# Deformable sampling: transposes and products in batches of 16, products in tiles of 32 tokens, y distances on ScalarE

### What does this kernel compute?

```python
px = loc_x * Wp - 0.5
py = loc_y * Hp - 0.5
x0 = jnp.floor(px)
y0 = jnp.floor(py)
wx = px - x0
wy = py - y0
...
v = ((1 - wy) * (1 - wx))[..., None] * gather(y0i, x0i) + ((1 - wy) * wx)[..., None] * gather(y0i, x0i + 1) + (wy * (1 - wx))[..., None] * gather(y0i + 1, x0i) + (wy * wx)[..., None] * gather(y0i + 1, x0i + 1)
out = (v * mask[..., None]).sum(4)
```

### What was edited?

Transposes are issued for a batch of two units (16), then products for the two units before (16). Each product becomes four matmuls, each with the weights of 32 tokens as its 128 x 32 stationary matrix and all 88 columns moving, into its own 32 output partitions. The weights get four buffers instead of three, their transposed copies four instead of two. The y distances leave GpSimd: ScalarE computes |row - y| with one Abs activation for each of the four strip rows, with the row as its bias. From the second token tile on y distances, hats and masked hats are made for a tile at a time instead of half a tile. The transposes and projections of finished token tiles are placed ahead of a batch of products.

```diff
--- before.py
+++ after.py
@@ -603,7 +603,10 @@
 PIECES = 2
 PP = HPT // PIECES
 OPENING = 2 * UP
-TURN_AT = 5
+TURN_AT = 4
+BATCH = 2
+WBUF, TBUF = 4, 2 * BATCH
+MT_COLS = 32
 
 
 def conv_layer(nc, x, loads, mats, late, split, vecs, rows, cst, following):
@@ -662,11 +665,11 @@
 
         located = Located(ph, om, cst)
         hx = ph.sb("hx", [P, 2, HPT, W])
-        hd = ph.sb("hd", [P, 2, HPT, STRIP])
-        hy = ph.sb("hy", [P, 2, HPT, STRIP])
+        hd = ph.sb("hd", [P, 2, 2 * HPT, STRIP])
+        hy = ph.sb("hy", [P, 2, 2 * HPT, STRIP])
         pick = ph.sb("pick", [P, 2, HPT, NS])
-        wgt = ph.sb("wgt", [P, 3, UP, STRIP, W])
-        wgt_t = ph.sb("wgt_t", [P, 2, UP, P])
+        wgt = ph.sb("wgt", [P, WBUF, UP, STRIP, W])
+        wgt_t = ph.sb("wgt_t", [P, TBUF, UP, P])
         picked = ph.sb("picked", [P, HPT, GC, NS])
         core = ph.sb("core", [P, NT, C])
         core_t = ph.sb("core_t", [P, BP, W])
@@ -676,10 +679,10 @@
 
         assert SC + W <= CH // BP
         spare = [val[u][:, 0:BP, SC:SC + W] for u in range(2)]
-        names = ("dx_ready", "abs_ready", "hx_ready", "dy_ready", "dabs_ready", "hd_ready", "hy_ready", "pick_ready",
+        names = ("dx_ready", "abs_ready", "hx_ready", "dabs_ready", "hd_ready", "hy_ready", "pick_ready",
                  "wgt_ready", "flipped", "evacuated", "val_ready", "picked_ready", "group_ready", "normed",
                  "core_flipped", "core_evacuated", "mixed_ready", "added")
-        (dx_ready, abs_ready, hx_ready, dy_ready, dabs_ready, hd_ready, hy_ready, pick_ready,
+        (dx_ready, abs_ready, hx_ready, dabs_ready, hd_ready, hy_ready, pick_ready,
          wgt_ready, flipped, evacuated, val_ready, picked_ready, group_ready, normed,
          core_flipped, core_evacuated, mixed_ready, added) = (ph.sem(s) for s in names)
         w_high, w_low = split.high, split.low
@@ -699,6 +702,15 @@
 
         def piece_of_hx(i, piece):
             return hx[:, i % 2, after_opening(i, piece):(piece + 1) * PP]
+
+        HALVES = [(0, 1), (1, 2)] + [(2 * t, 2 * t + 2) for t in range(1, NT)]
+
+        def rows_of_halves(j):
+
+            first, end = HALVES[j]
+            t = first // 2
+            at, num = first % 2 * HPT, (end - first) * HPT
+            return t, slice(at, at + num), [om[:, t, axis * GP + at:axis * GP + at + num] for axis in (1, 2)]
 
         def part(i):
 
@@ -760,38 +772,32 @@
                 keep_busy(pe, banks[:, 3, 0:2 * P], cst[:, 0:2 * P], 5)
                 offsets(range(NT // 2, NT))
 
-                def turn(n, p):
-
-                    if p == 0:
-                        pe.wait_ge(wgt_ready, n + 1)
-                        if n < 2:
-
-                            pe.wait_ge(om_read, 4 * n + 3)
-                        else:
-                            pe.wait_ge(evacuated, n - 1)
-                    last = pe.transpose(flip[n % 2][:, p, :], wgt[:, n % 3, p].rearrange("t r x -> t (r x)"), const(cst, "ident"))
-                    if p == UP - 1:
-                        last.then_inc(flipped, 1)
-
-                def product_of(n, p):
-
-                    if p == 0:
-                        if n == 0:
-                            pe.wait_ge(om_read, NT)
-                            pe.wait_ge(edges, 2)
-                        pe.wait_ge(evacuated, n + 1)
-                        if n >= 2:
-                            pe.wait_ge(picked_ready, n - 1)
-                        if n in turn_core:
-                            flip_core(turn_core[n], n % 2)
-                        if n in mix_core:
-                            project_core(mix_core[n], n % 2)
-                    g = (n % TU * UP + p) // PT
-                    last = pe.matmul(val[n % 2][:, p, 0:SC], wgt_t[:, n % 2, p, :], vs[:, g].rearrange("p c k -> p (c k)"), start=True, stop=True)
-                    if p == UP - 1:
-                        last.then_inc(val_ready, 1)
+                def turn(n):
+                    pe.wait_ge(wgt_ready, n + 1)
+                    if n < 2:
+                        pe.wait_ge(om_read, 4 * n + 3)
+                    else:
+                        pe.wait_ge(evacuated, n - 1)
+                    for p in range(UP):
+                        last = pe.transpose(flip[n % 2][:, p, :], wgt[:, n % WBUF, p].rearrange("t r x -> t (r x)"), const(cst, "ident"))
+                    last.then_inc(flipped, 1)
+
+                def product_of(n):
+                    if n == 0:
+                        pe.wait_ge(om_read, NT)
+                        pe.wait_ge(edges, 2)
+                    pe.wait_ge(evacuated, n + 1)
+                    if n >= 2:
+                        pe.wait_ge(picked_ready, n - 1)
+                    for p in range(UP):
+                        g = (n % TU * UP + p) // PT
+                        for a in range(0, P, MT_COLS):
+                            last = pe.matmul(val[n % 2][a:a + MT_COLS, p, 0:SC], wgt_t[:, n % TBUF, p, a:a + MT_COLS], vs[:, g].rearrange("p c k -> p (c k)"), start=True, stop=True)
+                    last.then_inc(val_ready, 1)
 
                 def flip_core(t, s):
+                    if t:
+                        pe.wait_ge(added, t)
                     if t in Located.TILES[0]:
                         pe.wait_ge(normed, 2 * (t + 1))
                     else:
@@ -803,12 +809,20 @@
                     pe.matmul(spare[s], weight(mats, "L0_out_w"), core_t[:, :, :], start=True, stop=True).then_inc(mixed_ready, 1)
 
 
-                for n in range(units + 2):
-                    for p in range(UP):
-                        if n < units:
-                            turn(n, p)
-                        if n >= 2:
-                            product_of(n - 2, p)
+                for b in range(0, units + BATCH, BATCH):
+                    if b < units:
+                        for n in range(b, b + BATCH):
+                            turn(n)
+                    if b:
+                        for n in range(b - BATCH, b):
+                            if n in turn_core:
+                                pe.wait_ge(picked_ready, n - 1)
+                                flip_core(turn_core[n], n % 2)
+                            if n in mix_core:
+                                pe.wait_ge(picked_ready, n - 1)
+                                project_core(mix_core[n], n % 2)
+                        for n in range(b - BATCH, b):
+                            product_of(n)
                 pe.wait_ge(added, CH // TILE)
                 nextnorm.centre(pe, 0)
                 keep_busy(pe, banks[:, 1, :], idle_w, 3)
@@ -866,18 +880,22 @@
                     act.wait_ge(abs_ready, i * PIECES + piece + 1)
                     act.activation(d, d, ACT.Relu, scale=-1.0, bias=1.0).then_inc(hx_ready, 1)
 
-                def hat_y(i):
-                    d = hd[:, i % 2]
-                    act.wait_ge(dy_ready, i + 1)
-                    act.activation(d, d, ACT.Abs).then_inc(dabs_ready, 1)
-                    act.wait_ge(dabs_ready, i + 1)
+                def hat_y(j):
+                    t, some, (py, _) = rows_of_halves(j)
+                    d = hd[:, t % 2, some]
+                    act.wait_ge(located.row_ready, part(2 * t))
+                    if t >= 2:
+                        act.wait_ge(hy_ready, t)
+                    for r in range(STRIP):
+                        act.activation(d[:, :, r], py, ACT.Abs, scale=-1.0, bias=const(cst, "iota_r", r, 1)).then_inc(dabs_ready, 1)
+                    act.wait_ge(dabs_ready, (j + 1) * STRIP)
                     act.activation(d, d, ACT.Relu, scale=-1.0, bias=1.0).then_inc(hd_ready, 1)
 
                 def evacuate(n):
                     act.wait_ge(flipped, n + 1)
-                    if n >= 2:
-                        act.wait_ge(val_ready, n - 1)
-                    act.activation(wgt_t[:, n % 2], flip[n % 2], ACT.Copy).then_inc(evacuated, 1)
+                    if n >= TBUF:
+                        act.wait_ge(val_ready, n - TBUF + 1)
+                    act.activation(wgt_t[:, n % TBUF], flip[n % 2], ACT.Copy).then_inc(evacuated, 1)
 
                 def high_weights(m):
                     act.wait_ge(loads.late, 2 * 16)
@@ -905,8 +923,8 @@
                     i, u = n // HU, n % HU
                     evacuate(n)
                     if i + 1 < 2 * NT:
-                        if u == 2:
-                            hat_y(i + 1)
+                        if u == 2 and (i == 0 or i % 2):
+                            hat_y(1 if i == 0 else (i + 1) // 2 + 1)
                         elif 2 < u < 3 + 2 * PIECES:
                             (size_x if u % 2 else hat_x)(i + 1, (u - 3) // 2)
                     if n in others:
@@ -925,40 +943,35 @@
                 for k, grid in enumerate(("grid_x", "grid_y")):
                     pool.tensor_tensor(base[:, k], row(rows, "L0_offmask_b", k * GP, GP), const(cst, grid, 0, GP), ALU.add).then_inc(base_ready, 1)
 
```

(35 more changed lines are left out.)

### What did one profiled run look like?

How to read it: one execution, slowest core, us unless ns; L and a number is a source line. 1 busy time by engine, 2 the same in 40 slices (tenths; PEclk the granted TensorE clock), 3 DMA queues, 4 the chain that set the end, 5 groups by cost and what they waited for, 6 DMA issues and landing times. The chain is left out here.

```text
span 615.8 us, 15590 instructions; the slowest of 8 cores (611.0 to 615.8 us)
## 1 busy us (share of the span) xinstructions
PE 566.2 (92%) x5704; PEld 510.9 (83%) x5704; DVE 464.2 (75%) x652; ACT 369.8 (60%) x516; POOL 364.2 (59%) x224
## 2 busy tenths in 40 slices
PE   8979999999999999999999999988999766888876
PEld 7549999999999999999999999965787444566565
DVE  2768999999999999879888887756762685163645
ACT  3787677569657657756765774454665633363255
POOL 1059999999999999999999998210101322002010
PEclk8989999999999999999999999999999998799999
DMA  8100000000000000000000000065000000071000
GB/s 232 54 0 1 3 2 1 2 2 2 3 2 1 1 2 3 1 1 3 2 1 3 2 2 2 1 209 202 0 2 18 2 5 4 1 266 78 2 2 18
DMA packets 2521, 17.44 MB, mean 28 GB/s; under 512 B 784, under 2 KB 1168, under 8 KB 1936
## 3 DMA queue, kind: packets, MB, share of 16 engines
q1 hardware_dynamic: 2448, 16.45, 8.1%
HBM read 16.19 MB, written 0.26 MB: 27 GB/s over the span
## 5 line engine op out<-in xcount | busy, mean ns | idle before, releaser
L790 PE MATMUL l_banks<-l_vs,l_wgt_t 128*128 128x88 f32 x2304 | 345.3, 259 | 0.7 <-DVE l_picked L1051 0.4
L790 PEld LDWEIGHTS l_banks<-l_vs,l_wgt_t 128*128 128x128 f32 x2304 | 343.5, 191 | 1.8 <-issue 1.6
L950 POOL TENSOR_TENSOR l_wgt<-l_hx,l_hy 128x1024 f32<-128x1024 f32 x144 | 313.8, 2201 | 16.8 <-PE l_banks L772 12.2
L772 PE MATMUL l_banks<-cst,l_wgt 128*128 128x128 f32 x1152 | 311.6, 273 | 1.0 <-ACT l_wgt_t L880 1.0
L880 ACT ACTIVATE l_wgt_t<-l_banks 128x1024 f32<-128x1024 f32 x144 | 147.4, 1024 | 113.2 <-PE l_banks L790 111.2
L772 PEld LDWEIGHTS l_banks<-cst,l_wgt 128*128 128x128 f32 x1152 | 202.6, 176 | 1.8 <-issue 1.8
L1051 DVE TENSOR_TENSOR l_picked<-l_banks,l_pick 128x704 f32<-128x704 f32 x144 | 127.2, 884 | 29.7 <-PE l_banks L790 28.8
L1057 DVE TENSOR_REDUCE l_core<-l_picked 128x8 f32<-128x792 f32 x128 | 123.4, 965 | 0.0
L1019 DVE TENSOR_TENSOR l_hx<-l_om,cst 128x1152 f32<-128x1152 f32 (+1 forms) x32 | 48.1, 1505 | 0.0
L862 ACT ACTIVATE l_hx<-l_hx 128x1152 f32<-128x1152 f32 (+1 forms) x32 | 36.7, 1147 | 5.0 <-DVE l_hx L1019 4.5
L867 ACT ACTIVATE l_hx<-l_hx 128x1152 f32<-128x1152 f32 (+1 forms) x32 | 36.6, 1144 | 0.2
(11 more groups left out here) (419 smaller groups left out, 793.5 us busy)
## 6 DMA issues: line engine op xcount, KB each, us to landing
bands<-in_bands SPq DMA_DIRECT2D x1, 6144.0 KB, 21.6
conv<-in_conv SPq DMA_DIRECT2D x1, 4096.0 KB, 17.5
late<-in_late SPq DMA_DIRECT2D x1, 2496.0 KB, 14.1
conv<-in_conv SPq DMA_DIRECT2D x1, 1024.0 KB, 6.3
x<-in_x SPq DMA_DIRECT2D x2, 256.0 KB, 4.4
cst<-in_cst SPq DMA_DIRECT2D x1, 374.5 KB, 7.7
early<-in_early SPq DMA_DIRECT2D x1, 344.0 KB, 6.1
rows<-in_rows SPq DMA_DIRECT2D x1, 344.0 KB, 6.6
```

What stands on the lines that cost most here:

```text
L772: last = pe.transpose(flip[n % 2][:, p, :], wgt[:, n % 3, p].rearrange("t r x -> t (r x)"), const(cst, "ident"))
L790: last = pe.matmul(val[n % 2][:, p, 0:SC], wgt_t[:, n % 2, p, :], vs[:, g].rearrange("p c k -> p (c k)"), start=True, stop=True)
L950: pool.tensor_tensor(wgt[:, n % 3], hx[:, i % 2, u * UP:(u + 1) * UP, :].unsqueeze(2).broadcast_to([P, UP, STRIP, W]), hy[:, i % 2, u * UP ...
```

### How long did it take before?

| | us |
|---|---|
| Median of 3 runs (614.72 to 636.81) | 615.49 |
| Span of the profiled execution, slowest core | 615.8 |
| Span of the other cores | 611.0 to 615.7 |
| TensorE matmuls busy | 566.2 |
| TensorE weight loads busy | 510.9 |
| VectorE busy | 464.2 |
| ScalarE busy | 369.8 |
| GpSimd busy | 364.2 |

### What was expected?

TensorE sets the sampling loop's pace; once it is faster, GpSimd's 2.28 us a unit is the floor, 17 us below today. Less 3 to 4 us for VectorE and 2 to 3 us for batch ends, about 10 us remain: 605 us (597 to 613).

### What happened to the run time?

Change in run time: +3.6%.

| | before | after |
|---|---|---|
| Median us | 616.55 | 639.1 (636.45 to 646.14) |
| Ratio to before | 1 | 1.0363, 95% interval 1.0317 to 1.041 |
| Profiled execution, slowest core | 615.8 | 638.0 (others 631.6 to 636.7) |

The change made the kernel 3.6% slower. The ratio leaves out the one execution of each kernel in which a die ran longer at a lower clock, the medians do not. In the profiled execution cores 0 and 1 had a lower granted clock (0.81 between 60 and 200 us), so the stage is read from cores 3 and 6, which had a clock of 0.98 to 1.00 there and took 631.6 and 634.0 us. On core 6 the first transpose starts at 44.3 us, against 46.0 us before, and the last pick (VectorE's product that keeps the strip that applies) at 420.4 us against 399.1 us: all of the loss lies in the sampling loop.

A forecast was written before the change was run, and what follows sets the result against it.

The forecast's parts named there:

- TensorE's own pace: Sampling loop: a unit of eight pairs falls from 2.40 to 2.1 to 2.3 us, giving back 15 to 40 us.
- GpSimd as the next floor: Sampling loop: without y distances GpSimd still needs 2.28 us a unit, limiting the gain to 17 us below today.
- ScalarE's added small operations are hidden: Sampling loop: ScalarE's extra small distance operations cost nothing, since it is busy 64 to 69 us of 100.
- Two costs of the batches: Sampling loop: 3 to 4 us for VectorE's paired picks against two product buffers, 2 to 3 us for coarser first and last batch.
- VectorE at 2.33 us a unit: Sampling loop before the change: VectorE busy 96 and 89 us of each 100, read as 2.33 and 2.15 us a unit.
- The strongest way to the other side: Sampling loop: with two value buffers TensorE waits for VectorE every batch, about 0.25 us a unit over the floor; 618 to 628 us.

### Why was the prediction wrong?

The prediction was 605 us (597 to 613) with slower by over 2% at 0.08; the kernel took 639.1 us. The main cause is a wait that it did not list. ScalarE makes the x hats (the column weights) out of x distances that VectorE computes between its picks (the products that keep the strip that applies). In batches of 16 ScalarE reaches the x hats before VectorE has made their distances, stands for up to 3.7 us, and the copies of transposes behind it in its program hold TensorE and GpSimd. With that wait taken away and VectorE's work kept, the kernel took 615.2 us, 23.9 us less (25 us by the ratios); the whole loss was 22.5 us.

- TensorE's own pace: right. It was estimated at 2.1 to 2.3 us a unit (8 transposes and 8 products) from the rates of batched transposes and 32-wide matmuls elsewhere in the kernel. Undisturbed batches start 4.46 us apart, 2.23 us a unit, and 16 products take 2.56 us in them, 0.160 us each, inside the 0.15 to 0.18 us forecast.
- GpSimd as the next floor, at 2.28 us a unit or 17 us below today: not reached in the changed kernel. GpSimd's busy share between 200 and 300 us fell from 95% to 86% on core 6, and from 100 to 380 us it waited 30.1 us for transposes (8.8 us before). With ScalarE's wait taken away it was 97% busy there, at 2.32 us a unit. But the floor was no fixed one: GpSimd's product of weights took 2.20 us on the mean before and 2.01 us when VectorE made no x distances.
- ScalarE's added small operations are hidden, as it is busy 64 to 69% of the time: this is the step that failed. ScalarE was put at nothing on the strength of a busy share. The share stayed near (59 and 60%), but it says nothing of where an in-order engine stands. The prediction counted ScalarE's work and not its wait for x distances, which went from 4.5 us in 11 waits to 59.8 us in 25 on core 6. From the end of a unit's transposes to the end of its products there were two units of interleaved work, 2 x 2.40 = 4.8 us; for the second unit of a batch there are now 16 products, 16 transposes and 16 products, 2.56 + 1.90 + 2.56 = 7.0 us. The x distances stand behind the picks, the x hats behind the distances, and the next copies behind the x hats. The added operations themselves were not tried alone.
- Two costs of the batches were listed: 3 to 4 us for picks that come in pairs, and 2 to 3 us for the coarser first and last batch. The first is near what TensorE waited for picks in the changed kernel, 4.1 us over the loop on core 6, but too small for what VectorE costs. Even without ScalarE's wait the kernel only equals the one before (0.9961 of it), with VectorE 96 to 98% busy between 100 and 300 us. With the x distances left out it took 602.5 us, another 12.7 us less by the medians (11 us by the ratios). The prediction had VectorE at 2.33 us a unit in one of its two stretches, above the 2.28 us that it took as the floor; without ScalarE's wait a unit took 2.49 us in that stretch. That 602.5 us lies near the forecast of 605 us does not bear the forecast out, as work is missing in that run: it shows that the gain of TensorE is there when ScalarE does not wait and VectorE has room.
- The strongest way to the other side was told as TensorE waiting for VectorE at two product buffers, 0.25 us a unit over the floor, 618 to 628 us. That sum does not come out: 144 x 0.25 = 36 us over a floor 17 us below 615.5 us is 634 to 635 us. The engine named was right, the path was not: TensorE waited 4.1 us for picks over the loop on core 6, and 24.6 us for ScalarE's copies.
- The order of TensorE's work is what turns this on. With the transposes of one unit and then the products of one unit in turn, and tiles, buffers and y distances as changed, the kernel took 621.4 us; 17.7 us of the loss come from the batches. The tiles are a gain within batches: with whole products in batches the kernel took 664.5 us.

Not separated by a run: what the y distances on ScalarE and the additional buffers are worth alone.

### What carries over to other kernels?

Before an engine's order is made coarser, list for each in-order engine which of its waits hang on results that the new order makes later, and what stands behind that wait in its program; busy shares do not show it. When TensorE is made faster, the next limit must be read from the engine that is 90 to 96% busy beside it (here VectorE), and its side work (here two distance operations a half) moved with care, as their place between the picks was worth 38 us in the kernel before: with the two operations moved behind the seventh and ninth pick of a half, TensorE there waited 22.2 us for picks in 12 waits. Column tiles took a product of 88 columns from 0.221 to 0.160 us in batches, and each switch between tiled and whole matmuls takes back about 0.14 us, so here they paid in batches; in the order by unit a unit took 2.37 us with them and 2.40 us interleaved without.

### What did the runs show of the hardware?

- Batched whole matmuls were slower than interleaved ones: 0.221 us a product and 0.109 us a transpose in batches, 0.331 us the pair, and 0.30 us for the pair when a transpose stands between two products. No run separates the cause.
- VectorE's x distances, 36 x 32 elements a partition out of SBUF operands alone, took 1.35 us or up to 3.1 us of the same shape. Without ScalarE's wait, GpSimd's weight product fell from 2.21 to 2.01 us on the mean when the x distances were left out. In the kernel before with its x distances moved three units earlier, GpSimd's small y distances took 1.81 us on the mean where they took 0.70, and its core 3 shows how the two engines meet:

```profile
216.94 3.07 DVE L1019 TENSOR_TENSOR l_hx<-l_om,cst 128x1152 f32<-128x1152 f32 x1
```

```profile
216.76 2.04 POOL L950 TENSOR_TENSOR l_wgt<-l_hx,l_hy 128x1024 f32<-128x1024 f32 x1 [0.71 <-PE l_banks L772]
218.76 1.81 POOL L930 TENSOR_TENSOR l_hd<-l_om,cst 128x288 f32<-128x288 f32 x1
```

VectorE's instruction ends 1.2 us after GpSimd's product, about the 1.35 us that it takes when undisturbed, and GpSimd's next one ends 0.56 us behind VectorE's. The Trainium skill, GPSIMD Engine Reference, Key points, says that GpSimd shares its SBUF interfaces with VectorE and that VectorE instructions with two SBUF inputs contend; the runs agree, with up to 1.7 us more for one VectorE instruction here.

- A switch between whole and 32-wide matmuls costs about 0.14 us, an estimate from 2.37 us a unit with two of them and 2.23 us with one.
